# The place of ScalarE's turn of a numerator, ahead of or behind the sigmoids, in the state loop of a four-layer convolution network

## The chip, the cores and the metric

The kernel runs on one core of a Trainium2 chip. The metric is the device time of one launch in microseconds (us), here a median over several runs. The core has five engines with a queue of their own each, which run beside each other and meet only at semaphores: TensorE (PE in the profile, its weight loads PEld), VectorE (DVE), ScalarE (ACT), GpSimd (POOL) and SyncE (SP), which issues the DMAs.

## The reference

Four images of 32 x 32 pixels and 192 channels pass through four layers, each `x = x + layer(group_norm(x))`. Only layer 0 matters here, a two-dimensional state-space layer. Its core, for the 384 inner channels d and 16 states n, and for each of four orders of the pixels (by rows, by rows reversed, by columns, by columns reversed), is:

```
dt = softplus(dt @ W_dt + b_dt);  A = -exp(A_log)
log_dA = dt * A;                  dB_u = dt * B_mat * u
decay = exp(cumsum(log_dA));      h = decay * cumsum(dB_u / (decay + 1e-12))
y = sum over n of h * C_mat;      return y + u * D_param
```

Layer 1 is a 7 x 7 depthwise convolution with an MLP, layer 2 a 3 x 3 convolution on a hexagonal group, layer 3 a chunked state-space layer over the same four orders. The change touches none of them.

## The kernel before, in words

Inner channels lie on the 128 partitions (three blocks of 128), the 1024 pixels along the free dimension. Everything is float32. A loop over the four images (`Fori`, run on every engine) holds seven stages, separated by a barrier of all engines (`stage_end`); the state loop of layer 0 is the long one of them.

The state loop runs over 48 units (`UNITS`), one for each channel block d and state n, `u = 16 d + n`. Each unit needs four scans, k = 0 to 3, for the four pixel orders; k 0 and 1 work in row order, k 2 and 3 in column order. What one unit takes:

- ScalarE `weights(u)` (L578 to L588): two sigmoids of 2 x 1024 columns, the first for k 0 and 1, the second for k 2 and 3, written into slots of `RING` (14 slots, four a unit). It waits until TensorE has summed the states that held these slots (L584).
- A numerator, dt * u * B, in `NUM` (two buffers). GpSimd makes it for units 0 to 10 and the even units from 12 on (L414, called at L433 between its products k1 and k2 of the unit before); VectorE makes it for the odd units from 11 to 47, `ON_VECTOR` (L786, called at L804 behind scan k0 of the unit before). GpSimd's products k0 of a unit wait for its numerator (L427).
- ScalarE `turn(u)` (L571 to L576): copies the numerator into column order, in `NUMT` (two buffers). It waits for the numerator (L573), and for GpSimd's products of unit u - 2, which read the same buffer (L575). It releases product k2 of its unit (L429).
- GpSimd's four products, slot times numerator, in place (L431). They release the scans (L797).
- ScalarE `decays(u, 0)` and `decays(u, 1)` (L562 to L569): an Exp of 1024 columns into PSUM banks 0 and 1 for scans k 0 and 1, and one into banks 2 and 3 for k 2 and 3. As there is one buffer of each, `decays(u, 0)` waits for scan k1 of unit u - 1, and `decays(u, 1)` for scan k3 of unit u - 1 (L565).
- VectorE's four scans (L801), in place in the slots. k0 and k2 wait for their decay (L796). Between k0 and k1 VectorE makes the next numerator, in even units from 10 on, and `weigh(u - 1)` (L779), the product of the sum of states with C. Behind k2 of units 17 and 33 it copies a finished block out (L791).
- TensorE sums the four states of a unit in PSUM banks 4 and 5, and adds the weighed ones up in banks 6 and 7.
- SyncE loads the rows of B and C for a later unit, released by numerators and weighings (L333 to L346).

Sigmoid and Exp are in different activation tables, so ScalarE loads a table twice a unit: once ahead of the first sigmoid, shown under L587, and once ahead of the Exp that follows them, shown under L568. Nothing plans the order of a queue; it is written out by hand, and for ScalarE it is lines 590 to 606. The times in the profile do not carry unit numbers; they follow from counting the scans, four a unit.

Of the kernel before, what the change touches and what calls it, by code (L numbers as in the profile page):

```python
# [31 lines left out]
UNITS = DB * NS  # L32
HEADS = HD * ND
SLOTS = 14
ON_VECTOR = range(11, UNITS, 2)
# [27 lines left out]
def build(nc, x, win, conv0, small0, alog0, wx, wdt, wout, dw1, small1, w0, b0, w1, ke,  # L63
          win3, conv3, small3, wz3, wout3, wdt3, ident, group, tri, out, bc_rows):
    with ExitStack() as ctx:
# [114 lines left out]
        def banks(first, n=2, p=128):  # L180
            return PS[0:p, first:first + n, :].rearrange("p a n -> p (a n)")
# [10 lines left out]
        def grid(ap):  # L192
            return ap.rearrange("p (h w) -> p h w", h=SIDE)

        def turned(ap):

            return ap.rearrange("p (h w) -> p w h", h=SIDE)
# [112 lines left out]
        def stage_end(eng, b, n):  # L310

            settle(eng)
            eng.drain().then_inc(stage_done, 1)
            eng.wait_ge(stage_done, b * (5 * STAGES) + 5 * n)
            settle(eng)
# [143 lines left out]
        def _(act):  # L459
# [4 lines left out]
            with act.Fori(0, NB) as b:  # L464
# [97 lines left out]
                def decays(u, c):  # L562

                    if u >= 1:
                        act.wait_ge(h_ready, b * (UNITS * 4) + (4 * u - 2 + 2 * c))  # L565
                    else:
                        act.wait_ge(s_ready, b * (4 * DB) + (10 + 2 * c))
                    nc.scalar.activation(banks(2 * c), (DT, DTT)[c][:, u // NS, :], ACT.Exp,  # L568
                                         scale=A0[:, u:u + 1]).then_inc(decay_ready, 1)  # L569

                def turn(u):  # L571

                    act.wait_ge(num_ready, b * UNITS + (u + 1))  # L573
                    if u >= 2:
                        act.wait_ge(drive_ready, b * (UNITS * 4) + (4 * u - 4))  # L575
                    nc.scalar.activation(grid(NUMT[:, u % 2, :]), turned(NUM[:, u % 2, :]), ACT.Copy).then_inc(num_turned, 1)  # L576

                def weights(u):  # L578

                    for k in (0, 2):  # L580
                        if u % NS == 0:
                            act.wait_ge(s_ready, b * (4 * DB) + (u // NS * 4 + k + 2))
                        if 4 * u + k >= SLOTS:
                            act.wait_ge(h_summed, b * (UNITS * 4) + (4 * u - SLOTS + k + 2))  # L584
                        to = RING[:, (4 * u + k) % SLOTS:(4 * u + k) % SLOTS + 2, :]
                        s = S[:, u // NS, k:k + 2, :]
                        nc.scalar.activation(to.rearrange("p k t -> p (k t)"), s.rearrange("p k t -> p (k t)"), ACT.Sigmoid,  # L587
                                             bias=GCOL[:, 0:1], scale=A0[:, u:u + 1]).then_inc(weight_ready, 1)  # L588
# [9 lines left out]
                decays(0, 0)  # L598
                for u in range(UNITS):
                    decays(u, 1)  # L600
                    if u + 2 < UNITS:
                        weights(u + 2)
                    if u + 1 < UNITS:
                        decays(u + 1, 0)
                        if u:
                            turn(u + 1)
                stage_end(act, b, 1)

                square(0, SQ0, Y0)
# [724 lines left out]
```

## Time and profile before

| what | value |
|---|---|
| time, median of 3 runs | 4471.56 us (4460.09 to 4478.37) |
| the profiled execution, its own time | 4465.71 us |
| its span, first to last instruction | 4463.9 us |
| granted TensorE clock, mean share of full speed | 0.919 |
| TensorE busy | 3680.6 us, 82% |
| VectorE busy | 3404.2 us, 76% |
| ScalarE busy | 2903.9 us, 65% |
| GpSimd busy | 2721.8 us, 61% |
| image 0: first scan of unit 11 to first scan of unit 47 | 223.59 to 622.70 us |

Shares of the span are averages over stages with different limits. An instruction counts as busy from the moment that it starts, also while it waits for a port. The part "idle before" of a row is the time that the engine did nothing ahead of it, with what ended that. All rows below are of image 0; times count from the start of the span.

### The profile page before, as it was taken

The numbers are of one execution on the slowest core, as the hardware profiler recorded it, in microseconds if no ns is written. First come the engines' busy times: TensorE is split into PE (matmuls) and PEld (weight loads), VectorE is DVE, ScalarE is ACT, GpSimd is POOL, SyncE is SP. The second block draws the span as 40 slices with busy tenths as digits, with TensorE's granted clock in tenths as the row PEclk, the third lists the DMA queues.
The fourth block names the chain that finished last, engine by engine and source line by source line (L and its number), as shares of the span: only waits on it lengthen the run. The fifth ranks groups of instructions, "written<-read, shape, count | busy, mean of one in ns | idle before, by whom it ended". The sixth has DMA issues, their size and how long they took to land.

```text
span 4463.9 us, 30335 instructions
## 1 busy us (share of the span) xinstructions
PE 3680.6 (82%) x8480; PEld 1534.5 (34%) x8480; DVE 3404.2 (76%) x2200; ACT 2903.9 (65%) x2043; POOL 2721.8 (61%) x1329
## 2 busy tenths in 40 slices
PE   4888888889488888888948888888894888888888
PEld 1333333344133333334413333333441333333344
DVE  6999986176699998617669999862766999976276
ACT  6999963053699996305369999630536999953053
POOL 5999974120499997412059999741205999974120
PEclk7999998899699999889969999988996999999899
DMA  1222220000122222000012222200001222220000
GB/s 51 90 94 94 95 87 0 0 0 1 50 90 94 95 94 87 0 0 0 1 50 90 94 94 94 87 0 0 0 3 47 94 92 97 95 82 0 0 0 8
DMA packets 63262, 229.17 MB, mean 51 GB/s; under 512 B 8660, under 2 KB 9480, under 8 KB 61544
## 3 DMA queue, kind: packets, MB, share of 16 engines
q1 hardware_dynamic: 63080, 227.04, 15.3%
q8 instruction: 78, 1.28, 0.1%
q14 instruction: 104, 0.85, 0.1%
HBM read 223.34 MB, written 3.67 MB: 51 GB/s over the span
## 4 chain that ended last, share of the span: by engine, by line
PE 43%; DVE 25%; issue 17%; POOL 8%; ACT 5%; DMA 1%; DVEq 1%; SPq 0%; POOLq 0%; ACTq 0%
PE PS L997 42%; DVE ARENA L801 13%; POOL ARENA L431 7%; DVE ARENA L779 2%; DVE ARENA L771 2%; DVE PS L725 2%; ACT ARENA L587 1%; POOL ARENA L414 1%; DMA STREAM<-in_x 1%; PE PS L1215 1%; DVE ST L696 1%; DVE ARENA L968 1%; ACT ARENA L576 0%; ACT L587 0%; DVE ARENA L925 0%
## 5 line engine op out<-in xcount | busy, mean ns | idle before, releaser
L997 PE MATMUL PS<-ARENA,IDENT 128*128 128x512 f32 x3872 | 1874.1, 626 | 421.9 <-DVE ARENA L801 262.5
L431 POOL TENSOR_TENSOR ARENA<-ARENA 128x1024 f32<-128x1024 f32 x768 | 1859.2, 2455 | 62.6 <-ACT ARENA L576 56.7
L801 DVE TENSOR_TENSOR_SCAN ARENA<-PS,ARENA 128x1024 f32<-128x1024 f32 x768 | 1701.3, 2267 | 29.0 <-POOL ARENA L431 24.2
L997 PE MATMUL PS<-ARENA 128*128 128x512 f32 (+6 forms) x3312 | 1368.5, 574 | 109.3 <-DVE ARENA L968 27.8
L997 PEld LDWEIGHTS PS<-ARENA,IDENT 128*128 128x128 f32 x3872 | 710.9, 195 | 1585.6 <-DVE ARENA L801 683.2
L997 PEld LDWEIGHTS PS<-ARENA 128*128 128x128 f32 (+4 forms) x3312 | 598.5, 186 | 866.6 <-issue 740.6
L587 ACT ACTIVATE ARENA<-ARENA,GCOL,A 128x2048 f32<-128x2048 f32 x384 | 783.8, 2087 | 8.4 <-DVE ARENA L771 6.0
L393 POOL TENSOR_TENSOR ARENA<-ARENA 96x1024 f32<-96x1024 f32 (+1 forms) x136 | 324.5, 2386 | 444.3 <-ACT ARENA L516 433.7
L576 ACT ACTIVATE ARENA<-ARENA 128x1024 f32<-128x1024 f32 x192 | 384.4, 2002 | 0.0
L665 ACT ACTIVATE ARENA<-ARENA,A 128x4608 f32<-128x4608 f32 x48 | 197.7, 4135 | 174.4 <-PE PS L997 174.0
L454 POOL COPY ARENA<-ARENA 128x1024 f32<-128x1024 f32 x36 | 59.9, 1676 | 333.1 <-PE PS L1215 274.9
L568 ACT ACTIVATE PS<-STREAM,A 128x1024 f32<-128x1024 f32 x192 | 213.5, 1112 | 59.4 <-DVE ARENA L801 54.1
L779 DVE TENSOR_TENSOR ARENA<-PS,ARENA 128x1024 f32<-128x1024 f32 x192 | 233.5, 1216 | 24.1 <-PE PS L997 24.0
L968 DVE TENSOR_TENSOR ARENA<-ARENA 128x4608 f32<-128x4608 f32 x48 | 244.1, 5086 | 0.0
L587 ACT ACT_TABLE_LOAD x188 | 241.2, 1283 | 3.3
L568 ACT ACT_TABLE_LOAD x188 | 241.2, 1283 | 3.3
L568 ACT ACTIVATE PS<-ARENA,A 128x1024 f32<-128x1024 f32 x192 | 214.7, 1118 | 41.0 <-DVE ARENA L801 38.8
L414 POOL TENSOR_TENSOR ARENA<-ARENA 128x1024 f32<-128x1024 f32 x96 | 226.6, 2361 | 0.7 <-POOL ARENA L404 0.7
L486 ACT ACTIVATE GV<-GV,EPS 96x2 f32<-96x2 f32 x16 | 4.7, 295 | 316.3 <-DVE GV L708 316.3
L849 DVE TENSOR_TENSOR STREAM<-STREAM,PS 96x1024 f32<-96x1024 f32 x16 | 19.1, 1215 | 239.9 <-PE PS L997 239.9
L870 DVE SCALAR_TENSOR_TENSOR PS<-ARENA,DW,PS 96x1024 f32<-96x1024 f32 x160 | 191.0, 1278 | 0.0
L382 POOL MEMSET ARENA<- 128x3468 f32 x4 | 12.0, 2989 | 283.4 <-issue 283.4
(136 smaller groups left out, 2660.0 us busy)
## 6 DMA issues: line engine op xcount, KB each, us to landing
ARENA<-bc_rows SPq DMA_DIRECT2D x288, 512.0 KB, 4.1
STREAM<-bc_rows SPq DMA_DIRECT2D x96, 512.0 KB, 3.6
STREAM<-in_x SPq DMA_DIRECT2D x8, 768.0 KB, 5.6
ARENA<-in_w SPq DMA_DIRECT2D x8, 576.0 KB, 8.5
ARENA<-in_ke SPq DMA_DIRECT2D x4, 1008.0 KB, 12.7
out_x<-STREAM SPq DMA_DIRECT2D x4, 768.0 KB, 4.3
ARENA<-in_wout SPq DMA_DIRECT2D x8, 288.0 KB, 10.1
ARENA<-in_win SPq DMA_DIRECT2D x4, 480.0 KB, 14.0
```

Source lines behind the costliest of these rows:

```text
L393: nc.gpsimd.tensor_tensor(to, to, slots[:, i % 2, :], ALU.add).then_inc(prod_used, 1)
L414: nc.gpsimd.tensor_tensor(NUM[:, u % 2, :], DTU[:, u // NS, :], BS[u % 2], ALU.mult).then_inc(num_ready, 1)
L431: nc.gpsimd.tensor_tensor(slot, slot, by, ALU.mult).then_inc(drive_ready, 1)
L568: nc.scalar.activation(banks(2 * c), (DT, DTT)[c][:, u // NS, :], ACT.Exp, scale=A0[:, u:u + 1]).then_inc(decay_ready, 1)
L576: nc.scalar.activation(grid(NUMT[:, u % 2, :]), turned(NUM[:, u % 2, :]), ACT.Copy).then_inc(num_turned, 1)
L587: nc.scalar.activation(to.rearrange("p k t -> p (k t)"), s.rearrange("p k t -> p (k t)"), ACT.Sigmoid, bias=GCOL[:, 0:1], scale=A0[:, u:u ...
L665: nc.scalar.activation(EE[n % 3], DIFF, ACT.Exp, scale=A3[:, j + 3 * k:j + 3 * k + 1]).then_inc(e_ready, 1)
L779: v.tensor_tensor(CM[:, u % 2, :], banks(4), CS[:, u % 2, :], ALU.mult).then_inc(cm_ready, 1)
L801: v.tensor_tensor_scan(w, a, w, 0.0, ALU.mult, ALU.add).then_inc(h_ready, 1)
L870: ins = v.scalar_tensor_tensor(out, view, w, acc, ALU.mult, ALU.add)
L968: v.tensor_tensor(EE[n % 3], EE[n % 3], GT, ALU.mult).then_inc(m_ready, 1)
L997: return nc.tensor.matmul(to, w, x, start=start, stop=stop)
```

## The change

In units u of which the next one's numerator comes from GpSimd, `turn(u + 1)` is issued right behind `decays(u, 1)`, ahead of the sigmoids of unit u + 2 and of `decays(u + 1, 0)`. Where VectorE makes the next numerator it stays where it was. Turns 0 and 1 stand ahead of the loop (L593, L596) in both kernels. Nothing else is altered.

```diff
@@ -598,12 +598,14 @@
                 decays(0, 0)
                 for u in range(UNITS):
                     decays(u, 1)
+                    if u and u + 1 < UNITS and u + 1 not in ON_VECTOR:
+                        turn(u + 1)
                     if u + 2 < UNITS:
                         weights(u + 2)
                     if u + 1 < UNITS:
                         decays(u + 1, 0)
-                        if u:
-                            turn(u + 1)
+                    if u + 1 in ON_VECTOR:
+                        turn(u + 1)
                 stage_end(act, b, 1)
```

## Rows read from the trace of the kernel before

**Rows 1.** The page's costliest groups: count, busy us, mean ns, idle before, releaser.

```profile
L431 POOL TENSOR_TENSOR ARENA<-ARENA 128x1024 f32<-128x1024 f32 x768 | 1859.2, 2455 | 62.6 <-ACT ARENA L576 56.7
```

**Rows 2.** Busy time by stretch, units 11 to 46 (length, engines), and its scans.

```profile
223.60:622.70 399.10, 351.59 (x729) 133.63 (x728) 396.91 (x202) 380.88 (x248) 392.04 (x162) 0.97 0.27 92
...
L801 DVE TENSOR_TENSOR_SCAN ARENA<-PS,ARENA x146: 2254/2261/2281, 221.4 to 622.7; 128x1024 f32<-128x1024 f32 x146
```

**Rows 3.** Timeline of ScalarE, units 21 and 22: start, us, what, idle before.

```profile
334.49 1.12 ACT L568 ACTIVATE PS<-STREAM,A 128x1024 f32<-128x1024 f32 x1 [0.53 <-DVE ARENA L801]
335.62 1.28 ACT L587 ACT_TABLE_LOAD   x1
336.92 4.08 ACT L587 ACTIVATE ARENA<-ARENA,GCOL,A 128x2048 f32<-128x2048 f32 x2
...
342.31 1.12 ACT L568 ACTIVATE PS<-ARENA,A 128x1024 f32<-128x1024 f32 x1
343.37 1.97 ACT L576 ACTIVATE ARENA<-ARENA 128x1024 f32<-128x1024 f32 x1
```

**Rows 4.** Timeline of GpSimd, the same stretch.

```profile
323.33 10.30 POOL L431 TENSOR_TENSOR ARENA<-ARENA 128x1024 f32<-128x1024 f32 x4 [0.24 <-ACT ARENA L576]
333.58 2.37 POOL L414 TENSOR_TENSOR ARENA<-ARENA 128x1024 f32<-128x1024 f32 x1
335.89 9.34 POOL L431 TENSOR_TENSOR ARENA<-ARENA 128x1024 f32<-128x1024 f32 x4
345.48 2.35 POOL L431 TENSOR_TENSOR ARENA<-ARENA 128x1024 f32<-128x1024 f32 x1 [0.26 <-ACT ARENA L576]
```

**Rows 5.** Timeline of VectorE, the same stretch.

```profile
319.96 4.44 DVE L801 TENSOR_TENSOR_SCAN ARENA<-PS,ARENA 128x1024 f32<-128x1024 f32 x2
324.32 2.44 DVE L786 TENSOR_TENSOR ARENA<-ARENA,STREAM 128x1024 f32<-128x1024 f32 x1
...
327.82 8.82 DVE L801 TENSOR_TENSOR_SCAN ARENA<-PS,ARENA 128x1024 f32<-128x1024 f32 x4
...
337.74 8.82 DVE L801 TENSOR_TENSOR_SCAN ARENA<-PS,ARENA 128x1024 f32<-128x1024 f32 x4
```

**Rows 6.** Timeline of VectorE, unit 18.

```profile
298.91 4.46 DVE L801 TENSOR_TENSOR_SCAN ARENA<-PS,ARENA 128x1024 f32<-128x1024 f32 x2
303.29 1.31 DVE L786 TENSOR_TENSOR ARENA<-ARENA,STREAM 128x1024 f32<-128x1024 f32 x1
...
305.66 8.81 DVE L801 TENSOR_TENSOR_SCAN ARENA<-PS,ARENA 128x1024 f32<-128x1024 f32 x4
```

**Rows 7.** Timelines of VectorE and GpSimd, unit 10 and the start of unit 11.

```profile
208.00 2.29 DVE L801 TENSOR_TENSOR_SCAN ARENA<-PS,ARENA 128x1024 f32<-128x1024 f32 x1
210.48 5.49 DVE L786 TENSOR_TENSOR ARENA<-ARENA,STREAM 128x1024 f32<-128x1024 f32 x1 [0.19 <-POOL ARENA L431]
...
223.59 2.26 DVE L801 TENSOR_TENSOR_SCAN ARENA<-PS,ARENA 128x1024 f32<-128x1024 f32 x1
...
207.88 7.01 POOL L431 TENSOR_TENSOR ARENA<-ARENA 128x1024 f32<-128x1024 f32 x3
216.05 2.36 POOL L431 TENSOR_TENSOR ARENA<-ARENA 128x1024 f32<-128x1024 f32 x1 [1.16 <-DVE ARENA L786]
```

**Rows 8.** Timelines of ScalarE, GpSimd and VectorE, units 1 and 2.

```profile
107.73 1.12 ACT L568 ACTIVATE PS<-ARENA,A 128x1024 f32<-128x1024 f32 x1
108.79 1.10 ACT L568 ACTIVATE PS<-STREAM,A 128x1024 f32<-128x1024 f32 x1
...
110.97 2.35 POOL L414 TENSOR_TENSOR ARENA<-ARENA,STREAM 128x1024 f32<-128x1024 f32 x1
119.81 9.32 POOL L431 TENSOR_TENSOR ARENA<-ARENA 128x1024 f32<-128x1024 f32 x4 [6.49 <-ACT ARENA L576]
...
108.97 2.29 DVE L801 TENSOR_TENSOR_SCAN ARENA<-PS,ARENA 128x1024 f32<-128x1024 f32 x1 [0.37 <-ACT PS L568]
...
113.45 8.82 DVE L801 TENSOR_TENSOR_SCAN ARENA<-PS,ARENA 128x1024 f32<-128x1024 f32 x4
```

## The prediction

> **What bounds the kernel now.** I read the page's costliest groups first. GpSimd's products (L431) hold 1859.2 us of the span, and 56.7 us of idle time ahead of them wait for ScalarE's turn (L576), the instruction that the change moves [rows 1]. All of that is in the state loop of layer 0. Then I took the busy time by stretch for image 0, from the first scan of unit 11 to the first of unit 47 (units are numbered by the position of their four scans): 36 units in 399.1 us, with VectorE busy 396.9, GpSimd 392.0, ScalarE 380.9 [rows 2]. All three look full. That is no answer, since an instruction that waits for a port is counted busy; so I followed one pair of units, 20 and 21, engine by engine.
>
> The pair is closed by a ring of waits, and the rows give every link. GpSimd starts product k2 of unit 20 at 323.33 and ends it 2.31 later, at 325.64. VectorE has asked for numerator 21 at 324.32; it "takes" 2.44 there and 1.31 where no product is under way [rows 5, 6]. So it sits behind the product. The scan k1 of unit 20 starts at 327.82, the fourth of that row of four (spacing 2.19) at 334.38: this is k0 of unit 21, the end of unit 20's work. ScalarE's decay for unit 21 starts 0.11 later, at 334.49, since it overwrites the banks that k3 of unit 20 read. Behind it stand the sigmoids for unit 23 (336.92), the decay for unit 22 (342.31) and the turn of numerator 22 (343.37), 1.97 long; k2 of unit 22 starts at 345.48, with 0.26 idle ahead of it put down to the turn [rows 3, 4]. From 323.33 to 345.48 is 22.15, and (622.70 - 223.59) / 18 is 22.17 [rows 2, 7]. GpSimd's own work in a pair is 9 instructions of 2.32 = 20.9 and 1.0 in which it is held up by VectorE's numerator (10.30 for four against 9.34) [rows 4]. VectorE's own work is 11.10 + 9.92 = 21.02 (below). Neither is the bound; the ring is, and the turn of the even numerator is in it.
>
> **What the change moves.** No instruction is added or removed: 48 turns an image before and after, and the copy needs no table load of its own in either place. In the GpSimd numerators (units 2 to 10 and the even ones from 12 on) the turn moves ahead of the two sigmoids of unit u + 2 and the decay (u + 1, 0), so these three start later by a turn. The odd numerators from 11 on keep their place. No DMA or queue of SP is passed; SP waits for numerators and weighings alone.
>
> *The ring opens.* The turn of 22 no longer follows 342.31 but the decay at 334.49, and would end near 337.6. k2 of unit 22 is held by GpSimd's own order instead.
>
> *A new ring closes, in odd units.* The next unit's first scan needs the decay (22, 0), and this now has a turn ahead of it, while its head, the decay (21, 1), must still wait for the last scan of unit 20. Its links, start to start: scan k0 of 21 to decay 0.11; decay to turn 1.06; turn to table load 1.99; load to sigmoids 1.30; sigmoids to decay (22, 0) 5.39; that to the scan that needs it 1.24 (107.73 to 108.97, where the scan is marked as waiting for it) [rows 3, 8]. Sum **11.09**. Only turn to load isn't a link of this trace: from below 1.87 (were it to overlap as with a following activation), from above 2.1; I take its duration plus the 0.02 that lies ahead of a load, nearest to the row at 343.37. VectorE alone needs 9.92 in such a unit (334.38 to 344.30, the fourth scan of the next row) [rows 5]. It will stand idle 1.17.
>
> *Even units get shorter if the port is free.* In unit 18 numerator 19 met no product: 1.31, and the unit took 11.10 (second scan of the first row 301.11, fourth of the last 312.21) [rows 6]. In unit 20 it took 12.24 (322.14 to 334.38) [rows 5]. Which of the two holds after the change? Call x the start of unit 20. Numerator 21 is asked for at x + 2.18, and ends at x + 3.45; GpSimd's k0 of unit 21 follows 0.08 behind (215.97 to 216.05 [rows 7]). It makes k0, k1 and numerator 22 until x + 10.5; k2 needs the turn of 21, which ScalarE ends at x - 0.18 + 2.43 + 5.39 + 1.06 + 1.99 = x + 10.69, so k2 starts at x + 10.82 and six products of 2.32 end at x + 24.74. Numerator 23 is asked for at x + 22.19 + 2.18 = x + 24.37. It waits 0.37 for the last product and then has the port to itself, since GpSimd waits for that very numerator. From the end of a product to scan k1 it is 2.18 (325.64 to 327.82), so k1 comes at x + 26.92 instead of x + 26.74: 0.18 in the first pair, nothing in the next (the delay carries into the ring), 0.09 on average. **A pair then takes 11.09 + 11.10 + 0.09 = 22.28, against 22.17**: over 18 pairs +2.0 us an image. One ring of waits is given for another of nearly its length.
>
> A rule bears on this. The port pair that GpSimd and VectorE share is, says the Trainium skill (SBUF — State Buffer, Who interferes with whom), an exclusive lock where the VectorE operation has two SBUF inputs: whichever issues first has it for its whole instruction, and the other blocks until that ends. The rows at 324.32 and 303.29 agree. By the rule numerator 11 would have waited for the one product under way and taken at most 2.35 + 1.31 = 3.7; the trace has 5.49, the wait of two. By the rule the gain of the next paragraph would be 2.7 us an image, by the row it is 4.5; the sum goes by the row.
>
> *The entry, unit 10.* Numerator 11 took 5.49 since products k2 and k3 of unit 10 were under way until 214.89; the unit took 223.59 - 208.00 = 15.59 [rows 7]. GpSimd will have left by then: today it stands idle 6.49 for the turn of unit 2 (119.81), which moves to 108.79 + 1.06 = 109.85, so k2 starts behind numerator 3, at 110.97 + 2.33 = 113.3, 6.5 earlier [rows 8]. From there it is nearly without a break until unit 10 today, so it leaves unit 10 at 208.4; numerator 11 is asked for at 208.0 + 0.7 (next paragraph) + 2.2 = 210.9. Unit 10 then takes 11.10: **-4.5**. The first pair behind it starts with GpSimd some 0.5 less ahead: **+0.4**.
>
> *Units 2 to 9.* Eight units go by the new ring, 8 x 11.09 = 88.7, against 208.00 - 120.01 = 88.0 (the first in the row at 113.45, its fourth scan) [rows 7, 8]: **+0.7**. The 6.5 us that GpSimd gains here buy nothing by themselves: they are cover only.
>
> *The tail* (unit 47, the rest of the image) is unchanged: nothing there waits for a turn.
>
> **Sum.** +0.7 - 4.5 + 0.4 + 2.0 = -1.4 us an image, -5.6 for four. The profiled execution took 4465.7 (span 4463.9); it would take 4460. It lies 5.9 below the median of 4471.6 of the three runs, so against that median I predict **4466**. In words: no change that can be told.
>
> **Rivals.**
> (A) *Slower: numerator 23 still meets a product.* It decides on whether GpSimd has started k3 of the even unit when the numerator is asked for. If turns of odd numerators or weights hold GpSimd so late that it has not, even units stay at 12.24 and the pair is 11.09 + 12.24 = 23.33: +1.16 x 18 = +20.9, with +0.7 - 4.5 it is +17.1 an image, +68: 4540. For it: the pair of units 20 and 21 shows just this block, and GpSimd is busy 392.0 of 399.1 us [rows 2]. Against: k3 would have started 2.0 before the request. Chance 0.13.
> (B) *Faster: the ring opens and VectorE sets the pace.* Pair 21.02, -1.15 x 18 = -20.7, with -4.5 -25 an image: 4371. It needs the decay for the even unit in time, 9.92 - 1.24 behind the odd unit's start; the queue order gives 9.85. If ScalarE could start the odd decay earlier, its own work would bind: 22.15 less its 0.53 of idle, 21.6, which gives -0.55 x 18 - 4.5 = -14.4 an image, 4414. Chance of either 0.06.
> (C) *The turn does not start early.* If numerator 22 isn't ready when the decay (21, 1) ends, ScalarE stands with the sigmoids queued behind it, and k0 of 22 and all GpSimd's weights are late. Today numerator 22 ends at 335.95, and the turn would be asked for at 335.55: 0.4 short, pair 22.6. After the change GpSimd leads: numerator 22 ends at x + 10.5, the turn is asked for at x + 11.10 + 1.17 = 12.3. Should the lead not come, +0.45 x 18 + 0.7 = +8.8 an image, +35: 4507. Chance 0.06.
> A rule that speaks against the change is the price of a table switch, 2.66 us with its drain by the Trainium skill (ScalarE: Activation LUTs, What ACT_TABLE_LOAD costs). The new ring has two; by the page it would be 13.8 instead of 11.09 and the kernel about 190 us slower. Load to next activation is 1.30 in every row here [rows 3], so I give it no chance of its own.
>
> **Numbers.** Forecast 0.75. Its own range: the pair between 22.1 (turn to load 1.87) and 22.5 (numerator delayed 0.3 every time), -5 to +24 for four images, on -13 of the other terms; and runs of one kernel here spread over 18 us: 4450 to 4487. The range reaches a little towards A and C: 4446 to 4496. A measurement of this kernel can tell about 0.5% (22 us) from no change. Slower by more: A, C and a corner of the forecast, 0.18; faster: B and a corner, 0.08; same 0.74.
>
> **What would show it.** L576 vanishes as a releaser of the products; in unit 2 the 6.49 is gone. In odd units VectorE shows some 1.2 idle ahead of k0 of the even unit, put down to ScalarE's L568, about 20 us an image in place of none. Most L786 take 1.3 to 1.7 instead of 2.44, none 5.49, and GpSimd waits about 1 us a pair for it. The first scans of unit 11 and 47 lie 401 apart. The forecast is wrong if L786 stays near 2.44 (A), if no idle appears at L801 (B), or if L576 waits for L414 (C).

## The result, and the profile after

The changed kernel takes 4444.89 us, median of 5 runs (4444.54 to 4451.35), against 4470.95 of 5 runs of the kernel before (4460.09 to 4478.37; three of them are those of the table further up): ratio 0.9947, 95% interval 0.993 to 0.9963. A second comparison, with 5 and 23 runs, gave 0.9953 (0.9938 to 0.9968), 4445.7 against 4469.2. So it is faster, by half a per cent, where I had forecast 0.12% and "no change that can be told", and it lies 1 us below the low end of my range. The profiled execution of the changed kernel took 4451.35 with a span of 4449.6, 14.3 less than the span before. Of all the executions timed for this document one, of experiment 9, took 14557 us, and it is left out of every comparison.

From here on, lines behind L600 of the state loop have moved: the scans are L803 (L801 before), VectorE's numerator L788 (L786), the weighing L781 (L779).

The page's costliest groups (count, busy us, mean ns, idle before, releaser), of the changed kernel:

```profile
L431 POOL TENSOR_TENSOR ARENA<-ARENA 128x1024 f32<-128x1024 f32 x768 | 1787.3, 2360 | 115.2 <-DVE ARENA L788 91.9
L803 DVE TENSOR_TENSOR_SCAN ARENA<-PS,ARENA 128x1024 f32<-128x1024 f32 x768 | 1706.3, 2271 | 93.4 <-ACT PS L568 67.4
```

The products' mean fell from 2455 to 2360 ns, and 91.9 us of idle time now wait for VectorE's numerator, where 56.7 waited for the turn [rows 1]. The scans have 93.4 us of idle, mostly for ScalarE's decay. The view of who waits for the numerator and for the turn says the same (min/median/max ns):

```profile
L788 DVE TENSOR_TENSOR ARENA<-ARENA,STREAM x76: 1199/1208/1969, 208.9 to 3945.9; 128x1024 f32<-128x1024 f32 x76
its engine sat idle before it (us, times) until:
who waited for it (us, times):
  POOL ARENA L431: 91.9, 76
...
L576 ACT ACTIVATE ARENA<-ARENA x192: 1956/2007/2120, 84.9 to 3951.5; 128x1024 f32<-128x1024 f32 x192
its engine sat idle before it (us, times) until:
who waited for it (us, times):
  POOL ARENA L431: 21.9, 40
```

GpSimd waits for all 76 numerators, so none of them has a further product behind the one that may be under way when it is asked for. Half of them take 1.21 or less and none over 1.97, instead of 2.44 or 5.49 [rows 5, 7]. Busy time of image 0, units 11 to 46, and its scans:

```profile
217.70:619.80 402.10, 351.73 (x728) 133.27 (x728) 384.25 (x202) 381.97 (x248) 375.52 (x162) 0.97 0.27 92
...
L803 DVE TENSOR_TENSOR_SCAN ARENA<-PS,ARENA x146: 2257/2265/2292, 215.5 to 619.8; 128x1024 f32<-128x1024 f32 x146
```

402.1 against 399.1 [rows 2]: this stretch is *longer* than before, though VectorE and GpSimd are less busy (384 and 376 against 397 and 392). One pair of it, units 29 and 30 at its end, in the timelines of ScalarE, GpSimd and VectorE:

```profile
419.02 1.12 ACT L568 ACTIVATE PS<-STREAM,A 128x1024 f32<-128x1024 f32 x1 [0.44 <-DVE ARENA L803]
420.07 2.01 ACT L576 ACTIVATE ARENA<-ARENA 128x1024 f32<-128x1024 f32 x1
422.10 1.28 ACT L587 ACT_TABLE_LOAD   x1
423.40 4.08 ACT L587 ACTIVATE ARENA<-ARENA,GCOL,A 128x2048 f32<-128x2048 f32 x2
...
428.79 1.12 ACT L568 ACTIVATE PS<-ARENA,A 128x1024 f32<-128x1024 f32 x1
...
411.37 4.67 POOL L431 TENSOR_TENSOR ARENA<-ARENA 128x1024 f32<-128x1024 f32 x2 [1.17 <-DVE ARENA L788]
...
418.72 13.94 POOL L431 TENSOR_TENSOR ARENA<-ARENA 128x1024 f32<-128x1024 f32 x6 [0.35 <-ACT ARENA L576]
...
410.09 1.20 DVE L788 TENSOR_TENSOR ARENA<-ARENA,STREAM 128x1024 f32<-128x1024 f32 x1
...
412.34 8.82 DVE L803 TENSOR_TENSOR_SCAN ARENA<-PS,ARENA 128x1024 f32<-128x1024 f32 x4
...
430.03 2.29 DVE L803 TENSOR_TENSOR_SCAN ARENA<-PS,ARENA 128x1024 f32<-128x1024 f32 x1 [1.12 <-ACT PS L568]
```

The fourth scan of the row at 412.34 starts at 418.90: k0 of unit 29. The decay follows at 419.02, the turn 1.05 behind, the load 2.03, the sigmoids 1.30, the next decay 5.39, and the scan that waits for it at 430.03, 1.24 on: 11.13, the new ring link by link. GpSimd's two idles are the numerator (1.17) and the odd turn (0.35). It is the ring that was forecast, 0.04 longer than forecast.

What differs is ahead of it. Units 1 and 2, same engines:

```profile
118.93 1.12 ACT L568 ACTIVATE PS<-ARENA,A 128x1024 f32<-128x1024 f32 x1
119.99 1.10 ACT L568 ACTIVATE PS<-STREAM,A 128x1024 f32<-128x1024 f32 x1
121.03 1.99 ACT L576 ACTIVATE ARENA<-ARENA 128x1024 f32<-128x1024 f32 x1
...
129.73 1.12 ACT L568 ACTIVATE PS<-ARENA,A 128x1024 f32<-128x1024 f32 x1
130.78 1.10 ACT L568 ACTIVATE PS<-STREAM,A 128x1024 f32<-128x1024 f32 x1
...
113.67 9.35 POOL L431 TENSOR_TENSOR ARENA<-ARENA 128x1024 f32<-128x1024 f32 x4
...
120.17 2.29 DVE L803 TENSOR_TENSOR_SCAN ARENA<-PS,ARENA 128x1024 f32<-128x1024 f32 x1 [0.24 <-ACT PS L568]
...
130.96 2.29 DVE L803 TENSOR_TENSOR_SCAN ARENA<-PS,ARENA 128x1024 f32<-128x1024 f32 x1 [0.82 <-ACT PS L568]
```

GpSimd's 6.49 of idle is gone (113.67 follows the numerator at once [rows 8]). The two decays stand back to back, 1.06 apart, with no wait for VectorE between them, and the unit takes 10.79. And the entry, unit 10:

```profile
206.68 2.29 DVE L803 TENSOR_TENSOR_SCAN ARENA<-PS,ARENA 128x1024 f32<-128x1024 f32 x1 [0.85 <-ACT PS L568]
208.89 1.20 DVE L788 TENSOR_TENSOR ARENA<-ARENA,STREAM 128x1024 f32<-128x1024 f32 x1
...
211.14 8.82 DVE L803 TENSOR_TENSOR_SCAN ARENA<-PS,ARENA 128x1024 f32<-128x1024 f32 x4
```

GpSimd's rows at the same place:

```profile
204.15 4.66 POOL L431 TENSOR_TENSOR ARENA<-ARENA 128x1024 f32<-128x1024 f32 x2
210.17 2.36 POOL L431 TENSOR_TENSOR ARENA<-ARENA 128x1024 f32<-128x1024 f32 x1 [1.36 <-DVE ARENA L788]
```

Numerator 11 takes 1.20 instead of 5.49 [rows 7]. It is asked for at 208.89, and GpSimd's last product of unit 10 ends at 208.81, so the two miss each other by 0.1. The fourth scan of the last row starts at 217.70. So image 0 reads:

| stretch | before | after | difference | forecast |
|---|---|---|---|---|
| units 2 to 9 (first scan of 2 to first scan of 10) | 88.0 | 206.68 - 120.17 = 86.5 | -1.5 | +0.7 |
| unit 10 | 15.6 | 11.0 | -4.6 | -4.5 |
| units 11 to 46 | 399.1 | 402.1 | +3.0 | +2.4 |
| sum | | | -3.1 | -1.4 |

The forecast of the third row is the sum of its +0.4 and +2.0.

Over the four images the stretch from the first scan of unit 0 to the first of unit 47 fell from 2094.3 to 2080.2 us in sum, 14.1 of the 14.3 us between the two spans.

### The profile page after: what moved, and what is told of

The parts are those of the page before. It is cut to its first block, busy times and chain, and to the rows that moved or that the text cites. A ratio compares the mean times of both kernels' runs of the same rounds, so it can differ in the third digit from the quotient of the medians.

```text
span 4449.6 us, 30335 instructions
## 1 busy us (share of the span) xinstructions
PE 3677.1 (83%) x8480; PEld 1525.9 (34%) x8480; DVE 3329.9 (75%) x2200; ACT 2907.1 (65%) x2043; POOL 2653.3 (60%) x1329
## 4 chain that ended last, share of the span: by engine, by line
PE 47%; DVE 36%; issue 12%; ACT 2%; DMA 1%; DVEq 1%; POOL 0%; SPq 0%; POOLq 0%
PE PS L999 46%; DVE ARENA L803 22%; DVE ARENA L781 3%; DVE PS L727 2%; DVE ARENA L773 2%; DMA STREAM<-in_x 1%; PE PS L1217 1%; DVE ST L698 1%; DVE ARENA L788 1%; DVE ARENA L970 1%; DVE ARENA L927 0%; DVE ARENA L764 0%; DVEq L799 0%; DVE ARENA L727 0%; DVE PS L725 0%
## 5 line engine op out<-in xcount | busy, mean ns | idle before, releaser
L431 POOL TENSOR_TENSOR ARENA<-ARENA 128x1024 f32<-128x1024 f32 x768 | 1787.3, 2360 | 115.2 <-DVE ARENA L788 91.9
L803 DVE TENSOR_TENSOR_SCAN ARENA<-PS,ARENA 128x1024 f32<-128x1024 f32 x768 | 1706.3, 2271 | 93.4 <-ACT PS L568 67.4
L576 ACT ACTIVATE ARENA<-ARENA 128x1024 f32<-128x1024 f32 x192 | 385.6, 2009 | 0.0
L781 DVE TENSOR_TENSOR ARENA<-PS,ARENA 128x1024 f32<-128x1024 f32 x192 | 233.6, 1216 | 19.9 <-PE PS L999 18.6
L414 POOL TENSOR_TENSOR ARENA<-ARENA 128x1024 f32<-128x1024 f32 x96 | 227.3, 2367 | 0.7 <-POOL ARENA L404 0.7
```

Of the source, the lines that this page charges most:

```text
L414: nc.gpsimd.tensor_tensor(NUM[:, u % 2, :], DTU[:, u // NS, :], BS[u % 2], ALU.mult).then_inc(num_ready, 1)
L431: nc.gpsimd.tensor_tensor(slot, slot, by, ALU.mult).then_inc(drive_ready, 1)
L781: v.tensor_tensor(CM[:, u % 2, :], banks(4), CS[:, u % 2, :], ALU.mult).then_inc(cm_ready, 1)
L803: v.tensor_tensor_scan(w, a, w, 0.0, ALU.mult, ALU.add).then_inc(h_ready, 1)
```

## The experiments

Each kernel was timed beside the kernel before on the same chip; ratios have 95% intervals. "Loop" is the sum over the four images of the stretch just named, from the run's own trace: 2094.3 before, 2080.2 after.

**1. The kernel before, again.** No edit.

> The kernel before, unchanged, once more with its own trace. The theory has two parts. (1) The rings: the change shortens units 2 to 9 (88.0 to 86.5 us), the entry unit 10 (15.6 to 11.0) and lengthens the 18 pairs behind it (399.1 to 402.1), which explains some 12 to 14 us of the span and not the 26 us between the medians. (2) Slips: in the kernel before, VectorE's numerator asks for the port in the middle of a product, and now and then loses two products instead of one; image 1 has one such pair of 24.5 us. These slips differ from run to run and cost the median some 10 us beyond the profiled execution. Expected here: ratio 1.00, a spread of 10 us or more over the runs, and pairs of 22.2 with one to five of 24 or more in the trace. Rival (the 26 us are spread over the whole kernel): no pair above 22.6, and a spread of a few us.

4466.5 against 4469.2, ratio 0.9998 (0.9989 to 1.0007), 4459.9 to 4478.8. Its profiled execution had a span of 4476.9, 13.0 more than the first one's, but a loop of 2094.0: all 13 us lie outside the state loop. One pair of 24.5 stands in each of the two traces (2.3 us each). So part (2) of my theory is not borne out by them: slips exist, but in these two executions they are neither the difference between the two nor 10 us. What the executions without a trace hold stays open (see the section on the prediction, under *The size*).

**2. The changed kernel, again.** No edit.

> The changed kernel, unchanged, once more on the chip of these runs. Theory: ratio near 0.995 again (4445), a spread under 8 us since no numerator meets the middle of a product, L786 never above 2.0 us, units 2 to 9 at 10.81 each, pairs alternating between 22.13 and 22.47. Rival (chance of that one comparison): ratio nearer 0.998.

4445.7 (4442.6 to 4450.7), ratio 0.9953 (0.9938 to 0.9968). Loop 2079.6, pairs and units as expected, though some late pairs go 22.2 and 22.4 rather than 22.13 and 22.47. The spread of 8.2 is just over the bound I gave.

**3. Early in units 2 to 10 alone.**

```diff
-                    if u and u + 1 < UNITS and u + 1 not in ON_VECTOR:
+                    if u and u + 1 <= 10:
                         turn(u + 1)
...
-                    if u + 1 in ON_VECTOR:
+                    if 11 <= u + 1 < UNITS:
                         turn(u + 1)
```

> Only units 2 to 10 are turned early; from 11 on all turns stand behind the decay as before. Theory: units 2 to 9 go at ScalarE's own work, 8 x 10.81 = 86.5, unit 10 takes 11.0, and behind that the old ring of 22.16 a pair closes again: -1.5 - 4.6 = -6.1 us an image, -24 us against the profiled run of before, 4441; that is 10 us faster than the changed kernel by the traces. If the slips of part (2) of the theory are real they stay here, so that the median is nearer 4447, with a spread over 10 us. Rival (the gain comes from the products that no longer wait for L576 in the pairs): only -6 us, 4465, and L576 has to vanish as a releaser for more.

4447.8 (4445.4 to 4454.2), ratio 0.9955 (0.994 to 0.997): the whole gain of the change, from nine early turns an image, where the change has 27. Units 2 to 9 take 86.5 and unit 10 11.0; behind them the pairs are at 22.16 again. One pair in each image, and a second in image 0, is 24.5: numerator 19 came just after a product had started and waited it out. The numerators' view, and that one:

```profile
L788 DVE TENSOR_TENSOR ARENA<-ARENA,STREAM x76: 1199/2410/3354, 208.6 to 3946.1; 128x1024 f32<-128x1024 f32 x76
...
297.35 3.35 DVE L788 TENSOR_TENSOR ARENA<-ARENA,STREAM 128x1024 f32<-128x1024 f32 x1
```

With a median of 2.41 they wait for the port as before. These five pairs cost 11.7 us, and the loop is 2080.1; without them it would be 2068.4, some 12 us below the changed kernel's, where I had expected 10.

**4. Early from unit 12 on alone.**

```diff
-                    if u and u + 1 < UNITS and u + 1 not in ON_VECTOR:
+                    if u + 1 >= 12 and u + 1 < UNITS and u + 1 not in ON_VECTOR:
                         turn(u + 1)
...
-                    if u + 1 in ON_VECTOR:
+                    if u and (u + 1 <= 10 or u + 1 in ON_VECTOR):
                         turn(u + 1)
```

> Only the even units from 12 on are turned early; units 2 to 10 as before. Theory: units 2 to 9 stay at 88.0 and unit 10 at 15.6, the pairs go from 22.17 to 22.34, +3.0 us an image, +12 us by the traces, less the slips that vanish (10 us in the median): between no change and +12, 4471 to 4483. Rival (the gain is in the pairs): -20 us, 4450.

4476.9 (4474.0 to 4488.7), ratio 1.0023 (1.0014 to 1.0033): slower. The loop is 2105.5, +11.2; units 11 to 46 take 402.2 to 403.2, unit 10 stays at 15.6. The half of the change that opens the old ring is a loss, and the rival is out. Numerator 11 is unchanged here:

```profile
209.31 5.50 DVE L788 TENSOR_TENSOR ARENA<-ARENA,STREAM 128x1024 f32<-128x1024 f32 x1 [0.20 <-POOL ARENA L431]
```

**5. The turn of unit 2 alone.**

```diff
+                    if u == 1:
+                        turn(u + 1)
...
-                        if u:
-                            turn(u + 1)
+                    if 3 <= u + 1 < UNITS:
+                        turn(u + 1)
```

> Only the turn of unit 2 is early; all others stand behind the decay as before. It takes away the idle 6.49 of GpSimd and nothing else. Correct output. Theory: the lead isn't kept, since turn 3 in its old place ends 0.4 before GpSimd asks for it today, so that product k2 of unit 3 can move by 0.4 alone and all behind it by no more; numerator 11 still meets products and takes 5.5: unit 10 at 15.6, loop of an image within 0.5 us of before, time 4466 to 4469. Rival (the prediction as it was written: the 6.49 removed in unit 2 is what frees the port in unit 10): unit 10 at 11.0, -4.5 us an image, 4450.

4465.3 (4460.0 to 4472.6), ratio 0.9993 (0.9984 to 1.0002): no difference that can be told. Unit 10 still takes 15.6. The loop is 2090.4, 3.9 less than before, and 2.3 of that is the slipped pair, which this trace doesn't have. Timelines of GpSimd and VectorE:

```profile
113.19 9.31 POOL L431 TENSOR_TENSOR ARENA<-ARENA 128x1024 f32<-128x1024 f32 x4
122.44 2.37 POOL L414 TENSOR_TENSOR ARENA<-ARENA 128x1024 f32<-128x1024 f32 x1
130.62 6.99 POOL L431 TENSOR_TENSOR ARENA<-ARENA 128x1024 f32<-128x1024 f32 x3 [5.80 <-ACT ARENA L576]
...
209.68 5.49 DVE L788 TENSOR_TENSOR ARENA<-ARENA,STREAM 128x1024 f32<-128x1024 f32 x1 [0.20 <-POOL ARENA L431]
```

The 6.49 has gone from unit 2 and stands as 5.80 in unit 3. One early turn doesn't keep the lead; with nine it is there in unit 10 (3). How many of the nine are needed was not tried.

**6. and 7. A numerator that doesn't need the shared port**, in the kernel before and in the changed one.

```diff
-                    v.tensor_tensor(NUM[:, u % 2, :], DTU[:, u // NS, :], BS[u % 2], ALU.mult).then_inc(num_ready, 1)
+                    v.tensor_tensor(NUM[:, u % 2, :], banks(0), BS[u % 2], ALU.mult).then_inc(num_ready, 1)
```

The numerators of VectorE are then no numerators, and the output is wrong; the order of all instructions and all waits are the same. These two kernels serve to show the timing alone.

> The kernel before, in which VectorE's numerator reads PSUM banks 0 and 1 in place of dt * u, so that one of its two inputs isn't in SBUF; the numerators of the odd units from 11 on are wrong, all orders and waits are the same. Theory (the numerator waits for the port, and so closes the old ring behind product k2): L786 takes 1.2 us everywhere, unit 10 takes 11.0 in place of 15.6, the old ring is open and ScalarE's own work sets the pair, 21.6: -0.55 x 18 - 4.5 = -14 us an image, -58 in all, near 4412. Rival (the long numerators are not a matter of the port but of a semaphore or of the operation itself): L786 stays at 2.4 and the time at 4469.

> The same replacement in the changed kernel. Theory: the new ring (decay of the odd unit, turn, two sigmoids, decay of the even unit, scan) has no numerator in it, so it stays: odd units 11.11, even units 11.02, every pair 22.13 in place of 22.34: -0.2 x 18 = -3.7 us an image, -15 against the changed kernel, 4431. That would make the changed order some 19 us slower than the old one once the port is free: the sign of the change turns round. Rival (the pairs of the changed kernel are set by the port or by GpSimd as well): pairs near 21.6 and about 4410, as fast as or faster than the old order with the same replacement.

Old order: 4397.9 (4395.9 to 4400.4), ratio 0.9847 (0.9832 to 0.9862). New order: 4436.4 (4432.4 to 4440.0), ratio 0.9934 (0.9918 to 0.9949). The numerators of the old order, then a pair of the new order on VectorE:

```profile
L786 DVE TENSOR_TENSOR ARENA<-PS,STREAM x76: 1196/1199/1225, 209.8 to 3889.6; 128x1024 f32<-128x1024 f32 x76
```

```profile
404.68 2.29 DVE L803 TENSOR_TENSOR_SCAN ARENA<-PS,ARENA 128x1024 f32<-128x1024 f32 x1 [1.11 <-ACT PS L568]
406.89 1.20 DVE L788 TENSOR_TENSOR ARENA<-PS,STREAM 128x1024 f32<-128x1024 f32 x1
...
409.14 8.82 DVE L803 TENSOR_TENSOR_SCAN ARENA<-PS,ARENA 128x1024 f32<-128x1024 f32 x4
```

Both rings are borne out by this. In the old order all numerators take 1.2, unit 10 takes 11.3, and the later pairs are at 21.5 to 21.7, where ScalarE hardly idles (its own work); some of the first ones take 20.9, VectorE's own, while ScalarE is ahead, and the pairs at the changes of the channel block 22.05. In the new order nearly all pairs are 22.13, and the idle ahead of the even unit's scan (1.11, for the decay) is untouched: GpSimd and the port are not in that ring. The changed order, some 25 us faster as it stands, is 38 us slower once the port is free. For the old order I had expected 58 us of gain and got 70 (69.6 of them in the loop). For the new order I had expected 15 us against the changed kernel and got 9 by the medians, 13.0 by the loops.

**8. The turn ahead of the odd unit's decay**, from unit 12 on (behind it in units 2 to 10).

```diff
                 for u in range(UNITS):
+                    if 12 <= u + 1 < UNITS and u + 1 not in ON_VECTOR:
+                        turn(u + 1)
                     decays(u, 1)
-                    if u and u + 1 < UNITS and u + 1 not in ON_VECTOR:
+                    if u and u + 1 <= 10:
                         turn(u + 1)
```

> As the changed kernel, but from unit 12 on the turn of an even numerator stands ahead of the decay (u, 1) instead of behind it; in units 2 to 10 it stays behind. Correct output. Theory: ScalarE stands idle 0.5 ahead of that decay today (it waits for scan k3) and can use this for the turn, so k0 of the even unit comes at x + 21.7 instead of x + 22.2; but then GpSimd's own ring binds (nine instructions of 2.32, 0.08, and the numerator's 1.05 behind its last product): 22.05 to 22.1 a pair against 22.34, -4.5 to -5 us an image, -19 in all, 4426. Rival (the turn costs ScalarE's ring a full 2.0 wherever it stands ahead of the sigmoids): pairs stay at 22.2 to 22.5, 4445.

4441.8 (4439.6 to 4447.9), ratio 0.9945 (0.9932 to 0.9959). Nearly all pairs take 22.08, in the span I gave for GpSimd's ring, but five to eight an image, most of them at the changes of the channel block, take 22.3 to 22.9. The numerators' view:

```profile
L790 DVE TENSOR_TENSOR ARENA<-ARENA,STREAM x76: 1199/1707/2107, 209.2 to 3936.3; 128x1024 f32<-128x1024 f32 x76
```

With 1.71 they wait 0.5 for the last product, as that ring wants. The loop is 2073.2, 7 less than the changed kernel's instead of 19; why those pairs are longer was not followed. It has the best median of the kernels with the whole output, but its interval overlaps that of the changed kernel, so I don't claim it as faster than that one.

**9. Every third numerator on VectorE.**

```diff
-ON_VECTOR = range(11, UNITS, 2)
+ON_VECTOR = range(11, UNITS, 3)
```

> The changed kernel with ON_VECTOR = range(11, UNITS, 3): VectorE makes every third numerator from 11 on instead of every second, GpSimd the others. Correct output. Theory: ScalarE's and VectorE's rings would allow 10.8 + 10.8 + 11.3 = 32.9 for three units, but GpSimd has 14 instructions, 32.5, and then the numerator waits for its last product: 32.5 + 0.08 + 1.05 = 33.65, 11.2 a unit against 11.17: no gain, 4445 to 4455. Rival (fewer numerators on VectorE unload the bound, as ScalarE's own 10.8 a unit is it): -13 us an image, 4395.

4463.8 (4450.7 to 4469.3), ratio 0.9988 (0.9978 to 0.9999). Units 11 to 46 take 404.5 in image 0 (403.8 by the theory). The time is 9 us above the range that I gave: the loop, 2088.8, is 8.6 above the changed kernel's, and the rest of the difference is not in it. The rival is out: with 14 instructions in three units GpSimd is late for the numerator, whose median rises from 1.21 to 1.9:

```profile
L788 DVE TENSOR_TENSOR ARENA<-ARENA,STREAM x28: 1200/1884/1967, 208.3 to 3949.3; 128x1024 f32<-128x1024 f32 x28
L788 DVE TENSOR_TENSOR ARENA<-ARENA x24: 1639/1907/2359, 241.2 to 3915.7; 128x1024 f32<-128x1024 f32 x24
```

**10. The numerator a unit and a half ahead, all turns early.**

```diff
-                        if k == 0 and u + 1 in ON_VECTOR:
-                            dve.wait_ge(drive_ready, b * (UNITS * 4) + (4 * u + 2))
-                            numerator(u + 1)
+                        if k == 2 and u + 2 in ON_VECTOR:
+                            dve.wait_ge(drive_ready, b * (UNITS * 4) + (4 * u + 3))
+                            numerator(u + 2)
...
-                    if u and u + 1 < UNITS and u + 1 not in ON_VECTOR:
+                    if u and u + 1 < UNITS:
                         turn(u + 1)
...
-                    if u + 1 in ON_VECTOR:
-                        turn(u + 1)
```

> Made from the changed kernel: VectorE makes the numerator of the odd unit u + 2 in unit u, behind scan k2, a unit and a half earlier than before, and all turns are issued right behind the decay (u, 1). Correct output. Theory: GpSimd no longer waits for the numerator, its ring is its own work, 20.9 + 1.05 of blocked port = 21.95; ScalarE's own is 21.6, VectorE's 21.0 plus the wait for the product under way (0 to 2.3). Pairs of 21.95 to 22.2 against 22.34: -2.5 to -7 us an image, 4418 to 4436. Rival (a numerator in the middle of GpSimd's work loses two products each time, as in unit 10 before): pairs of 22.8 or more and slower than the changed kernel, 4475.

4470.1 (4464.9 to 4484.4), ratio 1.0004 (0.9994 to 1.0014): a miss. The steady pairs are 22.13, in the range, but this is the length of ScalarE's ring as in 7, and not GpSimd's own work, since GpSimd still waits for the numerator in every case:

```profile
L786 DVE TENSOR_TENSOR ARENA<-ARENA,STREAM x76: 1196/1198/6212, 203.8 to 3956.7; 128x1024 f32<-128x1024 f32 x76
...
  POOL ARENA L431: 95.6, 76
```

What loses are the places without a lead: the first numerator comes in unit 9 now, into the middle of GpSimd's products, and takes 5.7 to 6.2, so that units 9 and 10 take 15.6 and 11.7, 5.5 us an image more than in the changed kernel; and three or four pairs an image, most of them at the changes of the channel block, take 22.5 to 23.8. The loop is 2097.5, 17.3 more than the changed kernel's.

## Why the prediction was right, and where it was wrong

- *The old ring* was right: 22.16 a pair comes back wherever the even turns are late (3, 5), and it opens if the numerator is kept off the port (6). That the long numerator is a wait for GpSimd's product is shown by exchanging one operand: nothing else changes, and 2.43 becomes 1.20.
- *The new ring*, 11.09 and a pair of 22.28: measured 11.13 in a pair shown and 402.1 / 18 = 22.34 a pair. The pairs alternate between 22.13 and 22.47 where I had 22.19 and 22.37. Its two halves, the decay's ring and the 0.1 to 0.3 of waiting for GpSimd's last product, are separated by 7, where 22.13 stays.
- *The entry* was right in size, -4.6 for -4.5, and in part by luck. The reason as written, that removing the 6.49 makes all that follows 6.5 earlier, is too short: experiment 5 removes the idle of unit 2 and gains nothing, as GpSimd stands 5.80 in unit 3. And I had the last product of unit 10 end 2.5 us before numerator 11 (208.4 and 210.9); it ends 0.1 before (208.81 and 208.89), and 0.1 to 0.7 in the eight images of the two traces of the changed kernel. In units 2 to 9 GpSimd has five instructions of 2.32, 11.6 us a unit, so its lead melts; and the units went at 10.81 instead of the 11.09 of the next point, so that it melted by 8 x 0.28 = 2.2 us more than in my reckoning. With 0.1 us less of lead numerator 11 of image 0 would have met a product.
- *Units 2 to 9* is the step that failed: "eight units go by the new ring, 8 x 11.09". The ring needs the decay (u, 1) to wait for the last scan of the unit before, and I put that scan's end at the start of the next unit's first scan. They are one moment only while VectorE doesn't idle. In these units it idles 0.8 for the other decay, so its last scan ends that much earlier, the decay finds its bank free and stands 1.06 behind the first one. No ring closes, and ScalarE's own 10.81 is the bound: it has no idle time in these units. That term was +0.7 and is -1.5, -2.2 an image and -9 in all. I had reckoned with just this for the even units of the pairs (x - 0.18), but not here.
- *The size.* By the traces the change is worth -14.3 us where I had -5.6; the term above is nearly all of it. The medians differ by 24 to 26 us, so that 9 to 12 of these are not in the loops of the traces. Outside the loop the spans hold 2369.6 and 2382.9 us in the two traces of before, 2369.3 and 2361.2 in the two of after. These lengths go with TensorE's clock: they have 568.3, 596.1, 565.1 and 547.0 us at its lower level (granted 0.5, 1.2 GHz), and over the 12 traces of this document, from 547.0 to 596.1 us at that level, each us of it goes with some 0.45 us of length, to within about 1 us. At nearly the same share of the lower level before and after are alike, 2369.6 and 2369.3, so nothing shows that the change acts there, and the 13 us of experiment 1 go with the clock. Whether the clock is all of the rest stays open. Some executions of the kernel before took longer than the traced one (4465.71 at a mean of 0.919) at a higher mean clock, such as 4472.97 at 0.923; they have no trace. Over its 23 executions beside experiments 1 to 4 the time goes with the mean clock less closely (correlation -0.56) than over the 12 of experiment 4 (-0.93), whose trace has no pair over 22.9. Slipped pairs would do this; it is not shown that they do.
- *The rivals.* A (the numerator still meets products in every pair) is out by the median of 1.21; B (the ring opens for good) by the idle ahead of the even scans; C (the early turn waits for its numerator) by the missing idle ahead of L576. The chances, 0.18 for slower and 0.08 for faster, leaned the wrong way. The forecast of no change that can be told was near because every term of the sum is small, and not because each was right.

What was to be seen came mostly true: L576 is down from 56.7 to 21.9 us as a releaser (not gone, as the odd turns still hold GpSimd for 0.35), no numerator over 2.0, 15.8 us of idle at the scans in the stretch of image 0 where about 20 were expected, first scans 402.1 apart for 401.

## What to carry to other kernels

When three engines all look full, follow one period back from wait to wait until it returns to its start; the length of that ring, not a busy share, is the bound, and a busy engine may be a link only because it waits for a port. A change that cuts the ring is worth the distance to the next ring, which must be written out for each kind of stretch anew, with the idle times that it itself makes. Here the same reordering lost 0.1 to 0.2 us a pair, won 1.5 where no numerator of VectorE was in play, and won 4.6 at the one place where it kept two engines apart, where the margin was 0.1 us in image 0. Trying the two halves of the change by themselves told this in two runs.

## What the runs showed of the hardware

A numerator of VectorE that reads two operands from SBUF takes 1.20 us by itself. Asked for some 1.0 us into a product of GpSimd, it took 2.4: it waited for that product and then ran, though the next product followed at once, which took 3.36 instead of 2.35 (the row of four at 323.33 [rows 4]). Asked for 0.24 to 0.34 us into one, it took 5.5 in all 16 cases in the traces: it let the next product pass too. In experiment 10 it let up to two further products pass, and took up to 6.2. So the wait isn't bounded by one instruction of the other engine. In every case of 5.5 or more it ran only when GpSimd had nothing left but products that wait for this very numerator; what decides who gets the port between two products is not shown.

With one operand in PSUM it took 1.20 in all 76 cases beside the same products.

An instruction's busy time can hold such a wait: in units 11 to 46 of the kernel before VectorE and GpSimd were busy 397 and 392 of 399 us, and neither was the bound.
